# Moving the block sums of a ternary weight from GpSimd to VectorE

## The edit

VectorE makes s1, s6 and s7 for both pairs, in one function, before the in-place differences. GpSimd no longer makes any of these sums; in the last stage it joins the masks and stores the joined tiles. The waits of TensorE for s6 and s7 move to VectorE's semaphore, and the waits that stood ahead of GpSimd's first sum now stand ahead of VectorE's second. The data and the operations are the same.

```diff
--- before.py
+++ after.py
@@ -528,13 +528,10 @@
         return (48, 32, 16, 16)[s] * (pair + 1)
 
     def n_s1(pair, k):
-        return 24 * pair + k + 1
+        return 40 * pair + 3 * k + 1
 
     def n_s34(pair, k, i):
-        return 24 * pair + 8 + 2 * k + i
-
-    def n_ps(pair, k, i):
-        return 16 * pair + 2 * k + i
+        return 40 * pair + 24 + 2 * k + i
 
     def p_tiles(x):
         if not 8 <= x < 29 or x % 4 == 3:
@@ -789,32 +786,12 @@
                 join_w2(26)
                 join_w2(27)
 
-        def sum_w2(pair, k):
-            if k % 2 == 0:
-                e.wait_ge(d_br[k // 2], n_br(pair, k // 2))
-            if k >= 6 and pair == 0:
-                e.wait_ge(p_w2, 4 * k + 4)
-            e.tensor_tensor(b_s6(k), b_raw(k, 0), b_raw(k, 2), ALU.add, saturate=False).then_inc(p_s)
-            if pair == 0 and k < 2:
-                join_w2(28 + 2 * k)
-            e.tensor_tensor(b_s7(k), b_raw(k, 1), b_raw(k, 3), ALU.add, saturate=False).then_inc(p_s)
-            if pair == 0 and k < 2:
-                join_w2(29 + 2 * k)
-
-        e.wait_ge(t_m, n_m(63, M3))
-        e.wait_ge(a_h, n_h(63, H22))
-        for h in range(2):
-            e.wait_ge(d_hs[h], n_hs(31))
-        for j in range(2):
-            e.wait_ge(d_t2[j], n_t2(N_PRE - 2 + j))
-        for k in range(8):
-            sum_w2(0, k)
+        for r in range(28, 32):
+            join_w2(r)
         for x in range(8, 29):
             for r in p_tiles(x):
                 join_w2(r)
                 store_w2(r)
-        for k in range(8):
-            sum_w2(1, k)
 
 
     def tensor_program(e):
@@ -1062,9 +1039,9 @@
             elif i == 3:
                 e.wait_ge(v_s, n_s1(pair, k))
             elif i == 4:
-                e.wait_ge(p_s, n_ps(pair, k, 2))
+                e.wait_ge(v_s, n_s1(pair, k) + 2)
             elif i == 6:
-                e.wait_ge(p_s, n_ps(pair, k, 1))
+                e.wait_ge(v_s, n_s1(pair, k) + 1)
 
         def classical(n, s):
             x = 4 * n + s
@@ -1387,17 +1364,26 @@
             e.tensor_tensor(a_part(x, 0, 1), a_part(x, 0, 1), a_part(x, 0, 0), ALU.subtract).then_inc(v_as)
             e.tensor_tensor(a_part(x, 1, 0), a_part(x, 1, 0), a_part(x, 1, 1), ALU.subtract).then_inc(v_as)
 
-        def sum_s1(pair, k):
+        def sum_raw(pair, k):
             if k % 2 == 0:
                 e.wait_ge(d_br[k // 2], n_br(pair, k // 2))
             if k >= 6 and pair == 0:
                 e.wait_ge(p_w2, 4 * k + 4)
             e.tensor_tensor(b_s1(k), b_raw(k, 0), b_raw(k, 3), ALU.add, saturate=False).then_inc(v_s)
+            if k == 0 and pair == 0:
+                e.wait_ge(t_m, n_m(63, M3))
+                e.wait_ge(a_h, n_h(63, H22))
+                for h in range(2):
+                    e.wait_ge(d_hs[h], n_hs(31))
+                for j in range(2):
+                    e.wait_ge(d_t2[j], n_t2(N_PRE - 2 + j))
+            e.tensor_tensor(b_s6(k), b_raw(k, 0), b_raw(k, 2), ALU.add, saturate=False).then_inc(v_s)
+            e.tensor_tensor(b_s7(k), b_raw(k, 1), b_raw(k, 3), ALU.add, saturate=False).then_inc(v_s)
 
         def sum_s34(pair, k):
             if k % 2 == 0:
                 e.wait_ge(t_z, T_BASE[(5 if pair == 0 else 33) + k // 2])
-            e.wait_ge(p_s, n_ps(pair, k, 2))
+            e.wait_ge(v_s, n_s1(pair, 7) + 2)
             e.tensor_tensor(b_raw(k, 2), b_raw(k, 2), b_raw(k, 3), ALU.subtract, saturate=False).then_inc(v_s)
             e.tensor_tensor(b_raw(k, 1), b_raw(k, 1), b_raw(k, 0), ALU.subtract, saturate=False).then_inc(v_s)
 
@@ -1489,8 +1475,8 @@
             if x == 3:
                 post_classical(0)
             if 2 <= x < 6:
-                sum_s1(0, 2 * (x - 2))
-                sum_s1(0, 2 * (x - 2) + 1)
+                sum_raw(0, 2 * (x - 2))
+                sum_raw(0, 2 * (x - 2) + 1)
             if 5 <= x < 7:
                 sum_s34(0, 2 * (x - 5))
                 sum_s34(0, 2 * (x - 5) + 1)
@@ -1504,8 +1490,8 @@
             if x >= 8 and x % 4 == 3 and n != 8:
                 post_strassen(n)
             if 29 <= x < 33:
-                sum_s1(1, 2 * (x - 29))
-                sum_s1(1, 2 * (x - 29) + 1)
+                sum_raw(1, 2 * (x - 29))
+                sum_raw(1, 2 * (x - 29) + 1)
             if 33 <= x < 35:
                 sum_s34(1, 2 * (x - 33))
                 sum_s34(1, 2 * (x - 33) + 1)
```

## The program it belongs to

```python
def absmean_quant(w):
    scale = jnp.mean(jnp.abs(w))
    mask = (jnp.abs(w) >= scale * 0.7).astype(w.dtype)
    return jnp.sign(w) * mask

def attention(x):                      # 16 heads of 128, 4 key/value heads, linear attention
    sq, sk = elu(q) + 1, elu(k) + 1    # q, k, v = x @ W.T + b
    kv = einsum('bhsd,bhse->bhde', sk, v)
    qkv = einsum('bhsd,bhde->bhse', sq, kv)
    norm = einsum('bhsd,bhd->bhs', sq, sk.sum(axis=2))
    return (qkv / (norm[..., None] + 1e-6)) @ Wo.T

def ffn(x):                            # w1: 8192 x 2048, w2: 2048 x 8192
    h = gelu(x @ absmean_quant(w1).T + b1)
    return h @ absmean_quant(w2).T + b2

x = layernorm(x + attention(x))        # x: 4 x 4096 x 2048, float32
x = layernorm(x + ffn(x))
```

## The kernel as it stood

| | before |
| --- | --- |
| measured time, median | 2394.52 us |
| profiled execution, its own time | 2394.47 us |
| profiled span of the slowest core (core 5) | 2392.8 us |
| busy, whole span: TensorE, VectorE, ScalarE, GpSimd | 97%, 62%, 40%, 35% |
| 1620 to 1640 us: TensorE, VectorE, GpSimd busy | 20.00, 20.00, 18.21 us |
| 1660 to 1680 us: TensorE busy, granted clock | 15.54 us, 0.83 |
| 1940 to 1980 us: TensorE, VectorE, GpSimd busy | 29.49, 39.90, 40.00 us |
| 1940 to 1980 us: matmuls, granted TensorE clock | 112, 0.83 |
| 1980 to 2020 us: matmuls, granted TensorE clock | 187, 1.00 |

### Profiler output for the unedited kernel

The page is one execution under the profiler, slowest core; times in us unless marked ns, Lnnn a source line. Parts: engine busy times, 40 slices in busy tenths (PEclk is TensorE's granted clock), DMA queues, the critical chain, the costliest instruction groups (busy, mean ns, idle before and its releaser), DMA issues.

```text
span 2392.8 us, 32340 instructions; the slowest of 8 cores (2378.9 to 2392.8 us)
## 1 busy us (share of the span) xinstructions
PE 2312.9 (97%) x10884; PEld 1052.7 (44%) x10884; DVE 1473.3 (62%) x1704; ACT 951.4 (40%) x1239; POOL 846.2 (35%) x486
## 2 busy tenths in 40 slices
PE   6999999999999999999999999998999989899998
PEld 2444444444444444444444444433344434344443
DVE  2322444454568766666678787479756789854454
ACT  0134577743423566666566666301345410000000
POOL 3000000004435554545467777393322368000000
PEclk9999999999999999999999999989999989999999
DMA  9996887687756987887667776853788865355444
GB/s 170 204 224 194 214 200 194 157 239 245 266 228 187 266 272 264 261 262 261 234 214 240 242 256 211 290 164 123 240 289 298 314 213 174 127 192 193 158 158 141
DMA packets 128480, 525.39 MB, mean 220 GB/s; under 512 B 12480, under 2 KB 45248, under 8 KB 88000
## 3 DMA queue, kind: packets, MB, share of 16 engines
q1 hardware_dynamic: 62800, 356.58, 45.7%
q0 software_dynamic: 19040, 82.85, 14.9%
q10 hardware_dynamic: 46480, 83.90, 10.3%
HBM read 469.80 MB, written 90.70 MB: 234 GB/s over the span
## 4 chain that ended last, share of the span: by engine, by line
PE 77%; DVE 8%; DMA 8%; issue 3%; POOL 3%; ACT 1%; DVEq 0%; SPq 0%; ACTq 0%; POOLq 0%
PE PB L978 30%; PE PB L1118 19%; PE PB L905 9%; PE PB L942 4%; PE PB L879 3%; PE PB L872 3%; PE PB L838 2%; PE PB L969 2%; DMA x1s<-R 2%; DMA R<-xres 1%; DVE R L1401 1%; DMA R<-hd 1%; DVE R L1402 1%; PE PB L1086 1%; POOL R L728 1%
## 5 line engine op out<-in xcount | busy, mean ns | idle before, releaser
L978 PE MATMUL PB<-R,RW 128*128 128x512 bf16 x2400 | 537.6, 379 | 0.0
L1118 PE MATMUL PB<-R 128*128 128x512 fp8e4 x1716 | 406.8, 387 | 17.0 <-DVE R L1382 11.8
L978 PEld LDWEIGHTS PB<-R,RW 128*128 128x128 fp8e4 x2400 | 234.9, 98 | 282.9
L1118 PEld LDWEIGHTS PB<-R 128*128 128x128 bf16 x1716 | 170.4, 100 | 230.6 <-issue 36.6
L760 POOL TENSOR_TENSOR RW<-MC 128x1024 fp8e4<-128x1024 fp8e4 x120 | 253.0, 2141 | 6.5 <-DVE MC L1249 2.3
L905 PE MATMUL PB<-R,MB 128*128 128x512 bf16 x1024 | 231.1, 379 | 0.0
L978 PE MATMUL PB<-R,MC 128*128 128x512 bf16 x960 | 226.8, 379 | 0.0
L1118 PE MATMUL PB<-RW,R 128*128 128x512 fp8e4 x832 | 198.2, 381 | 4.9 <-DVE R L1388 4.9
L1631 ACT ACTIVATE MC<-MA,thr 128x2048 fp8e4<-128x2048 f32 x32 | 64.0, 2001 | 268.2 <-DVE MC L1407 129.9
L905 PEld LDWEIGHTS PB<-R,MB 128*128 128x128 bf16 x1024 | 100.1, 98 | 120.7
L764 POOL TENSOR_TENSOR MC<-MC,MB 128x512 int32<-128x512 int32 x58 | 73.2, 1263 | 213.4 <-DVE MB L1263 213.0
(11 more groups left out here) (170 smaller groups left out, 3405.9 us busy)
## 6 DMA issues: line engine op xcount, KB each, us to landing
MA<-w1h SPq DMA_DIRECT2D x125, 1024.0 KB, 6.7
R<-hd SPq DMA_DIRECT2D x64, 1024.0 KB, 6.8
MB<-w2h SPq DMA_DIRECT2D x108, 512.0 KB, 7.2
MA<-w2h SPq DMA_DIRECT2D x44, 1024.0 KB, 9.3
R<-xb POOLq DMA_DIRECT2D x32, 512.0 KB, 69.3
x1s<-R POOLq DMA_DIRECT2D x16, 1024.0 KB, 6.1
MB<-w2h SPq DMA_DIRECT2D x16, 1024.0 KB, 7.0
hd<-RW ACTq DMA_DIRECT2D x64, 256.0 KB, 5.6
```

Of the source, the lines that this page charges most:

```text
L978: ins = e.matmul(PB[m_bank(u, i)], w[:, dc * 128:(dc + 1) * 128], x[:, dc * 512:(dc + 1) * 512], start=(dc == 0), stop=(dc == 7))
L1118: ins = e.matmul(PB[z_bank(n, i)], a, w[:, j * 512:(j + 1) * 512], start=(s == 0 and kk + j == 0), stop=(s == 3 and kk + j == 4))
```

## Timing with the edit

Change in run time: -0.86%.

The changed kernel took 2373.34 us in its profiled execution and 2372.23 us in a second one, against 2392.36, 2392.89 and 2394.52 us before: a ratio of 0.9914, with a 95% interval of 0.9886 to 0.9943. The change makes the kernel about 20 us faster, and the forecast was 2377.5 us.

A forecast was written before the change was run, and what follows sets the result against it. TensorE was taken to bound the kernel, waiting for VectorE, slowed by GpSimd, in the two stretches where sums are made. The forecast was 2394.5 - 6 - 11 = 2377.5 us, range 2366 to 2388 us.

The forecast's parts named there:

- VectorE's sums run at 2.2 to 2.3 us once GpSimd is idle: Both pairs: VectorE makes 48 sums at 2.2 to 2.3 us instead of 16 at up to 5.9.
- In the second pair twelve sums and four activation sums need about 30 us, the other twelve and eight differences 44, and VectorE gains 13 us: Second pair: post-processing begins at about 1969 us, some 7 us earlier; the remaining sums and differences take 44 us against about 50.
- Of these 13 us TensorE, soon its own limit, takes 11: Second pair: of VectorE's 13 us gain TensorE takes some 11 us, which should last to the end.
- The first pair gives 6 us, most of it the 4.26 us wait for GpSimd's join: First pair: slowed masks end earlier, so most of TensorE's 4.26 us wait for the join goes; gain 6 us.
- VectorE's chain in the first pair stays about equal, since 24 sums at 2.2 us take what eight slow ones took, and begins some 4 us earlier: First pair, up to the first Strassen step: VectorE's chain keeps about its length but begins some 4 us earlier.
- The sum of 17 us: Whole kernel: gains of 6 us in the first pair and 11 us in the second, taken off 2394.5 us.
- Slower, if the sums were slow for another reason than GpSimd: Both pairs: 32 more sums at 5.9 us add up to 190 us, some 2550 us; slower by over 2%: chance 0.03.

## Review

### Why the prediction was right, and where its terms were off

The forecast was 2377.5 us, and the kernel took 2373.34 and 2372.23 us. The main cause: VectorE and GpSimd took turns at sums with two inputs in SBUF, and VectorE, which TensorE waits for while the block sums are made, lost 3.7 us to a GpSimd sum (a sum took 5.87 us beside one, and a new one began every 2.20 us without). Giving it the 32 sums cost it 2.20 us each instead. The proof is a run that put 16 sums back on GpSimd beside the second pair, on other data and awaited by nobody: VectorE's sums went from 2.28 to 5.90 us and the kernel from 2373 to 2425 us. With fills in their place, which read nothing, GpSimd was as busy and the time stayed at 2373.81 us.

- *VectorE's sums run at 2.2 to 2.3 us once GpSimd is idle.* Right: 2.28 us each in both pairs, but for one beside a join (3.35). VectorE ran 32 more instructions in the changed kernel and was busy 7 us less.
- *In the second pair twelve sums and four activation sums need about 30 us, the other twelve and eight differences 44, and VectorE gains 13 us.* Right: 29.6 us (1931.69 to 1961.26) against 37.1 before, and 44.2 against 49.9, together 13.1 us.
- *Of these 13 us TensorE, soon its own limit, takes 11.* Too small: it took them all. As a mean over the cores, the stretch from the pair's first sum to step 32 fell from 33.3 to 24.5 us, the next four steps rose by 1.9, and the rest fell by 6.2: some 13 us. With the second pair alone changed the kernel took 2382.03 us, 11.4 us less. VectorE's lateness reached further than was thought: in the stretch before step 32 it had no idle time after the change either (24.7 us busy of 24.8 on the slowest core, where TensorE still waited 3.56 us for an activation sum), and behind step 36 TensorE's waits for activation sums fell from 8.0 to 3.7 us, a mean over the cores. In all its waits from the first sum to the end fell from 18.2 to 8.4 us; the other 3 us go with the clock, which the prediction had left out (granted 0.87 before and 0.95 after in the stretch to step 32, a mean over the cores).
- *The first pair gives 6 us, most of it the 4.26 us wait for GpSimd's join.* The size was about right, the reason only in part. With the first pair alone changed the kernel took 2386.1 us, 7.3 us less. In the changed kernel steps 0 to 7, the ordinary products, fell from 125.1 to 118.6 us as a mean over the cores, but TensorE's wait for the join only from 5.5 to 2.4, and on the slowest core it was still 3.74 us: the last tile's load now ended after everything else (the mask before that join waited 5.07 us for it), and the join itself took 3.17 us, as before, because VectorE was already making a sum beside it. All of TensorE's waits within these steps fell from 9.5 to 5.9 us, and the remaining 3 us go with the clock: granted 0.95 before and 0.98 after. Behind the wait for the join it was 0.50 for 5 us before (1576.5 to 1581.5 us) and 0.52 for 2.9 us after (1574.6 to 1577.5), that is 1.2 instead of 2.4 GHz, and the 64 products of that step took 16.43 and 15.30 us; eight products behind the 4.88 us wait of the second pair took 3.57 us, 1.89 at the full clock. How much of the join's gain comes from the faster mask, and how much from the sums that no longer stand before the join in GpSimd's program, the runs do not separate: before, on the slowest core, the join began 1.23 us after a sum had ended, released by the mask.
- *VectorE's chain in the first pair stays about equal, since 24 sums at 2.2 us take what eight slow ones took, and begins some 4 us earlier.* It began 4.3 us earlier, counted from step 0 as a mean over the cores, and from the first sum to the first activation sum it took 78.2 us on the slowest core, against 80.4. The reason given was short: the eight sums had taken 39.5 us, not the 52.8 of the 24. Before, two of the differences were slow as well (5.91 us each), and VectorE stood idle for 11 us between sums, waiting for TensorE's products.
- *The sum of 17 us.* About 20 were measured in the time of the slowest core, and 21 as a mean over the cores, 8 in the first pair and 13 in the second.
- *Slower, if the sums were slow for another reason than GpSimd.* That did not come about. The sums were slow beside GpSimd's sums and joins, and only then.

The Trainium skill, in "SBUF — State Buffer", section "Who interferes with whom", says that a VectorE instruction with two SBUF inputs contends with a GpSimd instruction that reads SBUF and not with one that only writes, and that the one that comes second is blocked until the first has ended. The traces agree: 5.90 us beside sums and 2.29 us beside fills, and 5.87 us is about one operation of each, 3.82 and 2.20. The same section of the Trainium skill lets a VectorE instruction with one SBUF input go free outside the two-port modes; the statistics at 0.68 us beside a GpSimd sum agree.

### What to carry to other kernels

Sums that were shared between VectorE and GpSimd here, with both reading two operands from SBUF, were not done in parallel. Where work is shared in this way, add the two durations before splitting it, and give it to the engine that does it in less time if that engine is the one that is waited for. In the timeline the sign is that both engines show the same long duration for different operations, about the sum of what they take alone. A small operation paid as much as a large one: one of 0.68 us alone took 4.30 beside the sums, one of 2.28 took 5.90. What could stay on GpSimd here was work that only writes (fills left VectorE's sums at 2.29 us), or work at a time when VectorE reads PSUM and one SBUF operand (its moves out of PSUM kept 0.69 us beside a GpSimd sum).

### What was not expected

VectorE's total busy time is no measure of its load: it fell by 7 us when 32 sums at 2.20 us, 70 us of work, were added, because busy time counts the turns of the other engine. A mask with a single SBUF input, 1.28 us alone, was held up as well, to 4.84 us beside a GpSimd sum, while statistics with a single SBUF input were not; the runs here do not separate why. And GpSimd loses too, though less than the 3.7 us that VectorE does: its own sums took 5.87 us instead of 3.82, 2.05 us more.
